# Moving two rows of a residual add from TensorE to VectorE and one row of a gamma product from GpSimd to VectorE

### What does this kernel compute?

```python
gate = silu(edge_attr @ W1.T + b1) @ W2.T + b2 + adapt_logit(node types of both ends)
msg  = gate * h[dst] * (cw(distance) * mj)[:, None]        # mj = node_vec[dst]
agg  = segment_sum(msg, src, N) / clip(segment_sum(mj, src, N), 1e-8)[:, None]
y    = h + agg
g    = (y - mean(y)) / sqrt(var(y) + eps) * gamma + beta   # the layer's own norm
out  = layernorm(x + g)                                    # h is x
```

### What was edited?

In the dense stage GpSimd multiplies rows 0 to 7 of y by gamma and VectorE rows 8 to 16. TensorE's pass over x covers rows 0 to 14; to rows 15 and 16 of y VectorE adds x, in a new operation behind the gamma product, which waits for that product (s_fd). The semaphore on which TensorE starts its pass over y (s_vd) is raised by the new operation.

```diff
-GA = 9
+GA = 8
+XR = 2
...
-        s_gam, s_vd = sem("s_gam"), sem("s_vd")
+        s_gam, s_fd, s_vd = sem("s_gam"), sem("s_fd"), sem("s_vd")
...
                     V.tensor_tensor(y_t[q][:, GA:CJ, :], y_t[q][:, GA:CJ, :], p_gam.broadcast_to([P, CJ - GA, H]),
-                                    ALU.mult).then_inc(s_vd, 1)
+                                    ALU.mult).then_inc(s_fd, 1)
...
                     V.tensor_tensor(vsum[q], p_vx[h][:, i * CJ:(i + 1) * CJ, :], rs[f % 2][:, 0:CJ, :],
                                     ALU.mult).then_inc(s_vs, 1)
+                if on(3):
+                    k, q = n - 3, (f - 3) % TRING
+                    dve.wait_ge(s_fd, k + 1)
+                    V.tensor_tensor(y_t[q][:, CJ - XR:CJ, :], y_t[q][:, CJ - XR:CJ, :],
+                                    xc[:, bass.ds(k * CJ + (CJ - XR), XR), :], ALU.add).then_inc(s_vd, 1)
...
                     mm(row_z(w, a, b), ones[:, :], bet_k[:, :, :].broadcast_to([BK, b - a, H]), start=True, stop=False)
+                    b = min(b, CJ - XR)
                     mm(row_z(w, a, b), identf[:, :], xc[:, bass.ds(k * CJ + a, b - a), :], start=False, stop=False)
```

### What does the profiler show before the change?

The page is one execution under the profiler, slowest core; times in us unless marked ns, Lnnn a source line. Parts: engine busy times, 40 slices in busy tenths (PEclk is TensorE's granted clock), DMA queues, the critical chain, the costliest instruction groups (busy, mean ns, idle before and its releaser), DMA issues.

```text
span 861.7 us, 13890 instructions
## 1 busy us (share of the span) xinstructions
PE 639.7 (74%) x3490; PEld 502.2 (58%) x3490; DVE 708.9 (82%) x2424; ACT 472.8 (55%) x1316; POOL 711.5 (83%) x544
## 2 busy tenths in 40 slices
PE   0576887666866877757578758487628999999996
PEld 0466777665755766757577657476613555555553
DVE  5583999898889988979897768487938999999995
ACT  0545554454444454545454434244206999999996
POOL 7777888888888888888888888878659999999993
PEclk9986665777578666766865556656559999999999
DMA  7996544444434444434444434332244555555532
GB/s 244 413 412 200 89 93 81 87 88 86 89 62 79 85 89 87 88 64 92 72 87 88 88 52 72 67 69 17 11 112 137 200 192 192 192 187 191 196 119 116
DMA packets 76103, 107.44 MB, mean 125 GB/s; under 512 B 36978, under 2 KB 55938, under 8 KB 74242
## 3 DMA queue, kind: packets, MB, share of 16 engines
q1 hardware_dynamic: 40416, 95.55, 32.7%
q0 software_dynamic: 34496, 10.06, 15.9%
q10 hardware_dynamic: 1122, 1.04, 0.4%
HBM read 62.32 MB, written 44.29 MB: 124 GB/s over the span
## 4 chain that ended last, share of the span: by engine, by line
POOL 42%; PE 22%; issue 15%; DMA 13%; DVE 6%; ACT 1%; POOLq 0%; DVEq 0%; SPq 0%; ACTq 0%
POOL sums L458 26%; POOL arena L444 14%; DMA sums<-arena 11%; PE ps L1095 7%; PE ps L1075 7%; PE ps L1090 7%; PE ps L1074 2%; DVE arena L721 1%; DMA arena<-in_table,arena 1%; DVE ps L704 1%; POOL arena L476 1%; DVE ps L765 1%; DVE ps L782 0%; DVE arena L737 0%; DVE ps L734 0%
## 5 line engine op out<-in xcount | busy, mean ns | idle before, releaser
L458 POOL DMA_INDIRECT sums<-arena x196 | 309.2, 1578 | 69.1 <-issue 58.6
L444 POOL DMA_INDIRECT arena<-in_table,arena x196 | 194.3, 991 | 59.8 <-issue 50.9
L1025 PE MATMUL ps<-arena 128*128 128x196 bf16 x784 | 130.6, 357 | 59.2 <-ACT arena L516 59.0
L1038 PEld LDWEIGHTS ps<-arena 128*128 128x128 f32 x980 | 160.4, 251 | 13.8 <-DVE arena L811 5.5
L1038 PE MATMUL ps<-arena 128*128 128x50 f32 x980 | 154.0, 328 | 5.4 <-DVE arena L811 5.4
L1025 PEld LDWEIGHTS ps<-arena 128*128 128x128 bf16 x784 | 109.3, 144 | 72.7 <-ACT arena L516 65.1
L516 ACT ACTIVATE arena<-arena 128x512 bf16<-128x512 int32 x196 | 130.0, 716 | 27.3 <-DMA arena<-in_attr 14.5
L543 ACT ACTIVATE arena<-ps,arena 128x48 f32<-128x48 f32 x196 | 60.5, 389 | 92.1 <-issue 84.1
L523 ACT ACTIVATE arena<-ps,arena 128x512 bf16<-128x512 f32 x49 | 33.6, 686 | 139.1 <-PE ps L983 139.1
L581 ACT ACTIVATE arena<-ps,rs 128x48 f32<-128x48 f32 x536 | 106.9, 337 | 0.0
L721 DVE SCALAR_TENSOR_TENSOR arena<-arena 128x128 f32<-128x128 int32 x196 | 99.7, 545 | 0.0
(11 more groups left out here) (115 smaller groups left out, 1120.0 us busy)
## 6 DMA issues: line engine op xcount, KB each, us to landing
sums<-xc SPq DMA_DIRECT2D x14, 1400.0 KB
out<-arena SPq DMA_DIRECT2D x45, 408.0 KB, 2.4
xc<-in_x SPq DMA_DIRECT2D x44, 408.0 KB, 4.5
arena<-in_src_row SPq DMA_DIRECT2D x49, 256.0 KB, 3.3
arena<-sums SPq DMA_DIRECT2D x45, 225.0 KB, 2.6
arena<-sums SPq DMA_DIRECT2D x45, 200.0 KB, 2.5
arena<-in_attr SPq DMA_DIRECT2D x49, 80.0 KB, 4.0
arena<-in_table,arena POOLq DMA_INDIRECT x196, 4.2
```

What stands on the lines that cost most here:

```text
L444: pool.indirect_dma_start(tg[r][:, t, :], None, table, bass.IndirectOffsetOnAxis(ap=cols[:, g:g + 1], axis=0)).then_inc(s_tg[r], 16)
L458: pool.indirect_dma_start(sums, bass.IndirectOffsetOnAxis(ap=idx[r][:, t:t + 1], axis=0), agg[q][:, t, :], None, compute_op=ALU.add).then_ ...
L1025: last = mm(p_look[g][:, b * ZW:(b + 1) * ZW], above[f % 2][:, k, t * P:(t + 1) * P], zdiff[:, k, :], start=(k == 0), stop=(k == ZK - 1))
L1038: last = mm(p_agg[:, k * S:(k + 1) * S], mk[:, o:o + P], rhs[:, t, :], start=(t == k), stop=(t == C - 1))
```

### How long did it take before?

| what | value |
|---|---|
| median of 3 runs | 864.62 us (864.52 to 866.86) |
| profiled execution, its time | 863.94 us |
| profiled execution, its span | 861.7 us |
| PE busy | 639.7 us (74%) |
| DVE busy | 708.9 us (82%) |
| ACT busy | 472.8 us (55%) |
| POOL busy | 711.5 us (83%) |

### What was expected?

The prediction took a ring of waits between VectorE and TensorE to bound the dense stage: 4.29 us plus 0.05 and about 0.27 gives 4.61, taken as 4.57 against 4.46; 46 x 0.11 = 5 us slower, 869.5 us, range 863.5 to 874.

### What happened to the run time?

The kernel now needs 2.0% more time.

| | before | after |
|---|---|---|
| median | 864.57 us (863.96 to 866.86, 4 runs) | 881.68 us (880.75 to 882.89, 4 runs) |
| ratio, 95% interval | | 1.0200 (1.0184 to 1.0215) |
| span of the profiled execution | 861.7 us | 879.6 us |
| DVE busy | 708.9 us | 733.0 us |
| POOL busy | 711.5 us | 709.2 us |

The time is 17.1 us longer, 0.37 us for each of the 46 turns. The part over the edges takes as long as before: VectorE's first product of the dense stage starts at 641.3 us before and at 641.2 us after.

The account below looks back on a forecast made before the run.

Parts of the forecast that it names:

- VectorE's price for the add: Dense stage, VectorE: the add of 96 elements takes 0.18 us, about 0.27 with its wait for the gamma product.
- The ring that closes the turn: Dense stage: VectorE's next product waits for TensorE's y pass, which waits for the add; 4.29 us before, 4.61 after.
- The rest of the sum: Dense stage: some overlap brings the turn to 4.57 us, so 46 x 0.11 = 5 us slower.
- The release and weight load: Dense stage, before TensorE's y pass starts: estimated at 0.28 us a turn.
- The other side: Dense stage: add and wait fit VectorE's gaps, GpSimd's 4.34 us sets the turn, 859 us; chance of faster 0.12.

### Why was the prediction wrong: the new add is held by GpSimd, and its duration was taken from operations that aren't?

The main cause of the measured outcome, 881.68 us against 864.57: VectorE's new add of two rows reads both operands, y and x, from SBUF, and is held until the operation that GpSimd is running has ended. With the add reading gamma from PSUM in place of x, and nothing else changed, the kernel took 868.13 us, ratio 1.0040 against 1.0200. The hold is about 14 of the 17 us (0.0160 x 864.6).

- **Direction: right. Size: wrong.** 869.5 us was forecast with a range to 874; 5 us of loss were forecast and 17.1 measured.
- **VectorE's price for the add: the step that failed.** The prediction took 0.18 us of VectorE's time for 96 elements, and 0.27 us for the add and its wait on the gamma product, from operations of VectorE that read one operand from PSUM. For those it holds: with a PSUM operand the add takes 0.25 us each time, and the next operation starts 0.17 us after the add's start. With both in SBUF it takes 0.26 us when GpSimd is idle, and a median of 0.51 in the kernel as changed. Its end is tied to GpSimd: in 45 of 46 turns it comes 0.10 to 0.12 us after the end of GpSimd's multiply by the inverse deviation. An unused operation of the same kind, put into the kernel before, twice came just after the start of a GpSimd operation of 1.91 or 1.92 us, and took 1.77 and 2.00 us. The Trainium skill, page "SBUF — State Buffer", section "Who interferes with whom", states: "A DVE instruction with two SBUF inputs contends with a GpSimd instruction that reads SBUF". The same page of the Trainium skill, section "SBUF: two separate sides", states that whichever of the two starts first gets the shared ports for its whole instruction and that the other is blocked. By that rule, the trace agrees: the blocked add ends 0.11 us behind GpSimd's operation.
- **The ring that closes the turn: right in TensorE's part, without GpSimd's.** The prediction had VectorE's product, gamma product, add, TensorE's y pass and the next product. The hold puts GpSimd into the ring. From the timeline of the changed kernel: from VectorE's reciprocal (753.92) to GpSimd's multiply 0.44, the multiply 1.56, the held add ends 0.11 later, TensorE's y pass starts 0.10 after that (756.13), from there to VectorE's product 1.72 (757.85), and from the product to the next reciprocal 0.92. The sum is 4.85 us, which is the turn, 46 x (4.85 - 4.46) = 18 us more. GpSimd's own wait in this ring (0.44 us a turn) is thus an effect.
- **The late release of TensorE isn't needed for a loss, but it takes part in this one.** The unused SBUF operation, which left TensorE's release alone, cost 14.6 us (879.49 against 864.85), with a turn of 4.70 us and two turns of 6.57. In the changed kernel the product starts 0.11 us after the end of TensorE's y pass (757.74), and 1.89 us after the start of the sum of squares, where 1.77 is enough in the kernel with the unused operation. An earlier release of TensorE alone could thus win some 0.12 us a turn, 46 x 0.12 = 6 us, by an estimate from these rows. That wasn't tried.
- **The rest of the sum held, in part by sizes that cancel.** With the add reading PSUM, two turns were 4.71 and 4.44 us, mean 4.575, where the prediction took 4.57, and the loss was 3.3 us (predicted 5). From VectorE's product to the end of the add were 2.76 us in the mean of these two turns (2.69 in the prediction), and from TensorE's y pass to the product 1.72 (1.64). The release and weight load, an estimate of 0.28 us in the prediction, took 0.10 to 0.11. The product started 0.10 and 0.11 us after the end of that pass, the distance at which it followed it in the kernel before while it waited for it (756.47 and 756.58): the ring over TensorE sets this rest, by these rows. Against the kernel without the add (860.01 us) the add from PSUM costs 8.1 us; the same operation in the kernel before, releasing nobody, cost 2.7.
- **The other side.** The prediction's rival was 859 us, with GpSimd at 4.34 us a turn, should the add cost nothing. With the add left out, the kernel took 860.01 us and GpSimd's turn was 4.35. The balance of that step was right; the condition wasn't met.

### What carries over to other kernels?

Before an operation is given to VectorE beside a busy GpSimd, count its SBUF operands. In this kernel, with two of them the add lasted until GpSimd's running operation had ended (up to 0.94 us, and up to 2.00 for an unused one), and with one of them in PSUM 0.25 us. Then ask who waits for it: here TensorE's y pass did, and the hold went on through that pass into the turn. In the kernel before, every two-operand product and sum of VectorE in this stage has a PSUM operand; a change that adds the first without one should be priced apart. A hold of this kind is in no row of waits and no gap: it lies within the busy time of the held operation, so look for one line whose duration varies at one shape (257 to 936 ns) and for what its ends line up with.

### What did the runs show of the hardware?

- VectorE's add of 96 fp32 elements a partition takes 253 to 255 ns with one operand in PSUM, in all 46, under a busy GpSimd; with both in SBUF, 257 ns at the least and 936 at the most.
- GpSimd's operations stood back to back (754.36 + 1.56 = 755.92; the next from 755.88 to 757.81), and still the held add ended at 756.03. It waited for the end of one GpSimd operation, not for GpSimd to fall idle.
- The sum of squares, which reads 1,632 elements from SBUF beside the same GpSimd operations, was not held: 1.84 us in the kernel before and after. It has one input.
- The chain of waits put 90% of the slower stage on TensorE, whose y pass had gone only from 1.53 to 1.61 us in a turn longer by 0.39; "issue" of 6.0% was nearly all in it that pointed elsewhere. It stands where TensorE waits for the held add: the y pass at 756.13 has 0.30 us of "issue" before it.
